# One pipeline for MLP, routing and experts, with 32-row TensorE tiles and one gate multiplication per pair of quads

## The edit

The MLP phase and the expert phase become one phase, `rows_phase`, with one pipeline of 19 iterations and no barrier inside. In the first 8 iterations the MLP of pair i runs beside the normalisation of pair i-1 and the choice of experts of pair i-2, whose gates are kept for all pairs. From iteration 8 on the experts, the addition, the blur and the projection run on pairs i-8, i-9, i-10 and i-11, beside the last two pairs' routing.

Further:

- `weigh` is one operation of 128x1024 for both PSUM banks, and `gate` writes both banks after it; before, each bank had its own 128x512 operation and its own semaphore.
- `share` has 16 tiles of 32 rows x 32 columns with 256 moving columns, instead of 4 tiles of 64x64 with 512. The blur has tiles of 32 rows x 128 columns with 256 moving columns, instead of 64x128.
- Biases of the experts and the router are folded into the weights with the mean of the rows (`mix`, and a bias of 1.0 in `keep_xT`), so that the matmuls of `add_biases`, the transposes of the gates for them and four operations of VectorE per pair are gone. Rows are scaled by the reciprocal deviation on GpSimd before the transpose.
- The rows' gain and bias after the MLP's norm, and the centring of rows before the last norm, move from VectorE to ScalarE and to GpSimd.
- Transposed rows are stored with unbroken copies. The recurrence reads them with strides and writes its result into `H2`.

```diff
-def mlp_phase(core, w, d, blur, select, ident16, banks, XA, H2):
...
-def expert_phase(core, w, blur, select, ident16, banks, H2, X2T, XN3T, stats):
+def rows_phase(core, w, d, blur, select, ident16, banks, XA, H2, XN3T, stats):
...
+        def four_banks():
+            return banks[:, 0:2, :, 0:256]
+        def in_four(buf):
+            return buf[:, :].rearrange("p (a b n) -> p a b n", a=2, b=2)
...
         def stages(i):
-            return [p if 0 <= p < PAIR else None for p in (i, i - 1, i - 2, i - 3)]
+            return [p if 0 <= p < PAIR else None for p in (i, i - 1, i - 2, i - PAIR, i - PAIR - 1, i - PAIR - 2, i - PAIR - 3)]
...
+                def up(g):
+                    q, k = g // 4, g % 4
+                    if k == 0:
+                        pe.wait_ge(s["uT_kept"], q + 1)
+                    if g >= 3:
+                        pe.wait_ge(s["gelu_done"], g - 2)
+                    pe.matmul(bank(1 + g % 3), w["w1"][:, k * P:k * P + P], half(hnT, q % 2), start=True, stop=True)\
+                      .then_inc(s["up_done"], 1)
+                def down(g):
+                    q, k = g // 4, g % 4
+                    pe.wait_ge(s["gelu_done"], g + 1)
+                    if k == 0 and q >= 2:
+                        pe.wait_ge(s["x1_done"], q - 1)
+                    for t in range(T):
+                        at = (g % 4) * W + t * P
+                        mm = pe.matmul(bank(4 + q % 2)[:, t * D:t * D + D], mid[:, at:at + P], w["w2"][:, k * D:k * D + D],
+                                       start=(k == 0 and t == 0), stop=(k == 3), skip_group_check=True)
+                    mm.then_inc(s["down_done"], 1)
...
                 def gate(p, e):
+                    if p == 0 and e == 0:
+                        pe.wait_ge(s["x1_done"], QUADS)
+                        pe.wait_ge(s["select_cast"], 1)
                     if e == 0:
                         pe.wait_ge(s["parts_kept"], p + 1)
+                    pe.wait_ge(s["weighed"], E * p + e)
                     for l in range(2):
-                        pe.wait_ge(s[f"weighed{l}"], E * p + e)
-                        pe.matmul(bank(4 + l), select[:, e * P:e * P + P], half(pT[:, p % 2, :], l), start=True, stop=True)\
-                          .then_inc(s[f"spread{l}"], 1)
+                        mm = pe.matmul(bank(4 + l), select[:, e * P:e * P + P], pT[:, p * N2 + l * W:p * N2 + l * W + W],
+                                       start=True, stop=True)
+                    mm.then_inc(s["spread"], 1)
                 def share(p, e):
-                    pe.wait_ge(s["weighed0"], E * p + e + 1)
-                    pe.wait_ge(s["weighed1"], E * p + e + 1)
-                    for jp in range(2):
-                        r = slice(64 * jp, 64 * jp + 64)
-                        for l in range(2):
-                            mm = pe.matmul(bank(2 + jp)[64 * l:64 * l + 64, :], w["experts"][r, e * P + 64 * jp:e * P + 64 * jp + 64],
-                                           half(yb[r, e % 2, :], l), start=False, stop=(e == E - 1), skip_group_check=True)
+                    if p == 0 and e == 0:
+                        pe.wait_ge(s["gelu_done"], STEPS)
+                    if e == 0 and p:
+                        pe.wait_ge(s["mo_kept"], p)
+                    if e == 0 and p >= 2:
+                        pe.wait_ge(s["x2_kept"], p - 1)
+                    pe.wait_ge(s["weighed"], E * p + e + 1)
+                    for t in range(T):
+                        for j in range(PPT):
+                            r = slice(32 * j, 32 * j + 32)
+                            src = yb[r, (e % 2) * N2:(e % 2) * N2 + N2].rearrange("p (l t n) -> p l t n", l=2, t=T)[:, :, t, :]
+                            mm = pe.matmul(bank(j)[32 * t:32 * t + 32, 0:256], w["mix"][r, e * C:e * C + C], src,
+                                           start=(e == 0), stop=(e == E - 1), skip_group_check=True)
                     mm.then_inc(s["shared"], 1)
-                def turn_m(p):
...
+                def blur_rows(p, last):
+                    pe.wait_ge(s["mo_kept"], last)
                     pe.wait_ge(s["b_normed"], 2 * p + 2)
+                    if p == 0:
+                        pe.wait_ge(s["blur_set"], 1)
                     for j in range(PPT):
-                        for jp in range(2):
-                            for k in range(2):
-                                r = slice(64 * k, 64 * k + 64)
-                                src = xb[r, :].rearrange("p (q j c) -> p q j c", j=PPT, c=C)[:, :, j, :]
-                                pe.matmul(bank(6 + k)[:, jp * 2 * P:jp * 2 * P + 2 * P], blur[r, (j * 2 + jp) * P:(j * 2 + jp + 1) * P],
-                                          src, start=(j == 0 and jp == 0), stop=False, skip_group_check=True)
-                    for jp in range(2):
-                        for j2 in range(2):
-                            for k in range(2):
-                                r = slice(64 * k, 64 * k + 64)
-                                src = x2a[r, :].rearrange("p (q j c) -> p q j c", j=PPT, c=C)[:, :, 2 * jp + j2, :]
-                                mm = pe.matmul(bank(6 + k)[64 * j2:64 * j2 + 64, jp * 2 * P:jp * 2 * P + 2 * P], ident[r, 64 * k:64 * k + 64],
-                                               src, start=False, stop=(jp == 1), skip_group_check=True)
+                        for k in range(4):
+                            r = slice(32 * k, 32 * k + 32)
+                            src = xb[r, :].rearrange("p (l j n) -> p l j n", l=2, j=PPT)[:, :, j, :]
+                            pe.matmul(bank(k)[:, 0:256], blur[r, j * P:j * P + P], src, start=(j == 0), stop=False,
+                                      skip_group_check=True)
+                    for j in range(PPT):
+                        for k in range(4):
+                            r = slice(32 * k, 32 * k + 32)
+                            src = x2a[r, :].rearrange("p (l j n) -> p l j n", l=2, j=PPT)[:, :, j, :]
+                            mm = pe.matmul(bank(k)[32 * j:32 * j + 32, 0:256], ident[r, 32 * k:32 * k + 32], src,
+                                           start=False, stop=True, skip_group_check=True)
                     mm.then_inc(s["blurred"], 1)
...
+                for i in range(2 * PAIR + 3):
+                    a, f, g, m, n, b, c = stages(i)
+                    if a is not None:
+                        turn_u(2 * a + 1)
+                        for k in range(8):
+                            if k == 4 and a + 1 < PAIR:
+                                turn_u(2 * a + 2)
+                            if k == 6 and g is not None:
+                                turn_parts(g)
+                            if k == 7 and f is not None:
+                                turn_e(f)
+                            if 8 * a + k + 2 < STEPS:
+                                up(8 * a + k + 2)
+                            down(8 * a + k)
+                        if f is not None:
+                            route(f)
                     if m is not None:
                         gate(m, 0)
+                    if n is not None:
+                        turn_m(n, c)
+                    if b is not None:
+                        blur_rows(b, min(b + 2, PAIR))
+                    if m is not None:
+                        gate(m, 1)
                     if c is not None:
+                        turn_r(c, n)
                     if m is not None:
                         share(m, 0)
                         gate(m, 2)
                         share(m, 1)
                         gate(m, 3)
+                    if b is not None:
+                        turn_x2(b, n, c)
+                    if m is not None:
                         share(m, 2)
                         gate(m, 4)
                         share(m, 3)
+                        gate(m, 5)
+                    if a is None and g is not None:
+                        turn_parts(g)
+                    if a is None and f is not None:
+                        turn_e(f)
+                    if c is not None:
+                        project(c, b)
                     if m is not None:
                         share(m, 4)
                         gate(m, 6)
                         share(m, 5)
+                    if a is None and f is not None:
+                        route(f)
                     if m is not None:
                         gate(m, 7)
                         share(m, 6)
                         share(m, 7)
...
+                def keep_xT(p):
+                    act.wait_ge(s["e_turned"], p + 1)
+                    act.wait_ge(s["u_res"], 2 * p + 2)
+                    act.activation(XA[:, p * N2:(p + 1) * N2], both_banks(6), ACT.Copy, bias=1.0).then_inc(s["e_kept"], 1)
...
+                def center_e(p):
+                    pool.wait_ge(s["e_mean"], p + 1)
+                    if p:
+                        pool.wait_ge(s["e_turned"], p)
```

(121 more changed lines are left out.)

737 lines of the change are left out of this document (330 added, 407 removed).

## What the kernel has to compute

```python
x = x + L0_conv(_ln_c(x))        # patch embedding, attention, then h + gelu(LN(h) @ w1 + b1) @ w2 + b2
t = _to_tokens(x)                # one token of 32 channels per pixel
t = t + L0_ffn(_ln_t(t))         # router: softmax over 8 experts, best 2, renormalised;
                                 # each token: sum over its 2 experts of p * (x @ expert_w[e] + expert_b[e])
x = _from_tokens(t, x)
x = x + L1_conv(_ln_c(x))        # 5x5 blur of every channel
t = _to_tokens(x)
t = t + L1_ffn(_ln_t(t))         # y[n] = sigmoid(batchnorm(x @ W.T)[n] + y[n-1] @ V.T), 64 steps
x = _from_tokens(t, x)
```

## The kernel as it stood

| | before |
|---|---|
| median of 3 runs | 862.21 us (860.23 to 862.54) |
| profiled execution, own time | 863.07 us |
| profiled execution, span | 861.2 us |
| mean granted TensorE clock | 0.876 of full |
| busy share PE / weight load / DVE / ACT / POOL | 76% / 52% / 66% / 37% / 24% |

### One profiled run, no edit

One profiled execution on the slowest core, in us unless ns is written; L12 is line 12 of the kernel. 1 busy time (PEld: TensorE's weight loads), 2 busy tenths in 40 slices (PEclk: granted clock), 3 DMA queues, 4 the chain that ended last, 5 costly groups with the idle time before them and its releaser, 6 DMA issues. The chain is left out here.

```text
span 861.2 us, 13851 instructions
## 1 busy us (share of the span) xinstructions
PE 656.6 (76%) x4971; PEld 452.1 (52%) x4971; DVE 567.4 (66%) x1662; ACT 315.3 (37%) x729; POOL 205.0 (24%) x205
## 2 busy tenths in 40 slices
PE   3496686968678573999997478787797787854998
PEld 3374564747466452678766325344444344332786
DVE  3777869587786737754513588988987988522332
ACT  2152343434234331531452112444334344334455
POOL 0222232232323214044121112314313142121000
PEclk9696967789597776999999599999998999986999
DMA  6200000000000001000000000000000000000111
GB/s 233 117 2 1 2 0 0 0 0 0 0 0 2 1 0 50 2 1 0 0 0 0 0 1 1 1 1 1 1 2 1 1 1 2 1 1 0 50 74 74
DMA packets 2782, 13.37 MB, mean 16 GB/s; under 512 B 304, under 2 KB 560, under 8 KB 1968
## 3 DMA queue, kind: packets, MB, share of 16 engines
q1 hardware_dynamic: 2736, 12.77, 3.9%
HBM read 8.57 MB, written 4.19 MB: 15 GB/s over the span
## 5 line engine op out<-in xcount | busy, mean ns | idle before, releaser
L1293 DVE TENSOR_TENSOR e_yb<-banks,e_xnT 128x512 f32<-128x512 f32 x128 | 81.8, 683 | 26.4 <-PE banks L945 26.4
L238 PE MATMUL banks<-pack,a_xc 128*128 128x128 f32 x128 | 27.0, 363 | 77.5 <-DVE a_xc L541 64.7
L756 ACT ACTIVATE m_mid<-banks,pack 128x512 f32<-128x512 f32 x64 | 44.0, 687 | 76.3 <-PE banks L739 76.3
L955 PE MATMUL banks<-e_yb,pack 64*64 64x512 f32 x512 | 71.1, 626 | 0.0
L238 PEld LDWEIGHTS banks<-pack,a_xc 128*128 128x128 f32 x128 | 19.3, 184 | 82.3 <-DVE a_xc L541 69.4
L745 PEld LDWEIGHTS banks<-pack,m_mid 128*128 128x128 f32 x512 | 57.8, 192 | 1.9 <-issue 1.9
L745 PE MATMUL banks<-pack,m_mid 128*128 128x128 f32 x512 | 57.8, 274 | 0.0
L945 PE MATMUL banks<-e_pT,select 128*128 128x512 bf16 x128 | 44.2, 397 | 17.5 <-DVE e_yb L1293 16.2
L739 PE MATMUL banks<-m_hnT,pack 128*128 128x512 f32 x128 | 56.0, 595 | 0.0
L410 ACT ACTIVATE a_xnT<-banks,pack 128x256 f32<-128x256 f32 x32 | 16.3, 559 | 86.7 <-PE banks L238 86.7
L1460 DVE TENSOR_TENSOR XA<-XA,Y 128x128 f32<-128x128 f32 x64 | 18.7, 292 | 40.9 <-ACT Y L1426 40.9
(11 more groups left out here) (238 smaller groups left out, 1532.2 us busy)
## 6 DMA issues: line engine op xcount, KB each, us to landing
XA<-in_x SPq DMA_DIRECT2D x4, 1024.0 KB, 4.7
out<-XA SPq DMA_DIRECT2D x7, 512.0 KB, 2.6
pack<-in_pack SPq DMA_DIRECT2D x1, 1547.5 KB, 6.6
pack<-in_pack SPq DMA_DIRECT2D x1, 1062.0 KB, 5.7
pack<-in_pack SPq DMA_DIRECT2D x1, 579.0 KB, 3.2
select<-in_select SPq DMA_DIRECT2D x1, 512.0 KB, 4.0
dist<-in_dist SPq DMA_DIRECT2D x1, 512.0 KB, 4.9
out<-XA SPq DMA_DIRECT2D x1, 384.0 KB, 3.1
```

Source lines behind the costliest of these rows:

```text
L238: mm = pe.transpose(dst[:, t * P:t * P + P], src[:, t * P:t * P + P], ident)
L756: act.activation(mid[:, l, k * W:k * W + W], banks[:, l, 1 - k % 2, :], ACT.Gelu, bias=w["b1"][:, k:k + 1]).then_inc(s["gelu_done"], 1)
L955: mm = pe.matmul(bank(2 + jp)[64 * l:64 * l + 64, :], w["experts"][r, e * P + 64 * jp:e * P + 64 * jp + 64], half(yb[r, e % 2, :], l), sta ...
L1293: dve.tensor_tensor(half(yb[:, e % 2, :], l), bank(4 + l), half(xnT[:, p % 2, :], l), ALU.mult)\
```

## Timing with the edit

Change in run time: +3.2%.

| | before | after |
|---|---|---|
| median of 4 runs | 862.3 us | 888.0 us |
| profiled execution, own time / span | 863.07 / 861.2 us | 888.16 / 886.4 us |
| mean granted TensorE clock | 0.876 | 0.834 |
| busy PE / DVE / POOL | 656.6 / 567.4 / 205.0 us | 621.6 / 564.7 / 238.1 us |

The kernel became slower: the ratio on record is 1.0324, with a 95% interval of 1.0255 to 1.0393 (the two medians alone give 1.030). TensorE is busy for 35 us less, VectorE for 3 us less, and the span is 25 us longer. So the time went into waits. The slices of the page after the change show it: where the MLP had 9 for PE, there are 6 to 9, and where the experts had mostly 8 and 9 for DVE, there are mostly 5 to 7.

A forecast was written before the change was run, and what follows sets the result against it. It took TensorE to bound the MLP, VectorE the experts, with every engine half idle between. From 862 us, -30 - 63 + 50 = -43 us, rounded up a little for stalls, gave 820 us, range 792 to 845 us.

The forecast's parts named there:

- third term: MLP stretch: routing moves in, VectorE rises to some 19 us, 20 to 21 us per pair instead of 14, 50 us more.
- second term: Expert stretch: iterations lose the routing, 25 us per pair instead of 32.9, 63 us less over 8 pairs.
- first term: Between MLP and experts: the drained stretch of 30 us goes, since the first pair's gates are ready before the MLP ends.
- The rival: Expert stretch: latency-bound iteration, spread, multiply, share in turn, 31.5 us per pair, gain only 11 us, 871 us; slower: chance 0.07.

## Looking back

### Why the prediction was wrong

The prediction was 820 us, 43 us less than before; the kernel took 888.0 us against 862.3, 3.0% more by these medians. It had three terms and left the rest of the kernel as it was. Its signs were right for each term, its sizes were not, and all three misses point the same way.

**The third term failed most: routing inside the MLP.** The prediction said that the MLP would take 20 to 21 us per pair instead of 14, because TensorE's and VectorE's work per pair would be about equal, some 19 us each; that was 50 us more in all. It took 25.9 us per pair (first `w1` to last `w2` matmul: 207.6 us against 117.9), 90 us more. The sums of busy time came near: in that stretch TensorE was busy for 19.9 us per pair, at a granted clock of 0.90, and VectorE for 17.0, where the prediction had 19; its norms, slower beside GpSimd (30.7 us for 56), are in that. What failed was the step from work to time. Of the 90 us, about 41 are TensorE's longer busy time, which the term had; the other 48 or so are idle time of TensorE, which had none before, and for which the term left 1 to 2 us per pair. The routing's operations stand in the same in-order queues as the MLP's, and the two engines took turns: TensorE waited 16 us in front of the gate transposes for VectorE and GpSimd to deliver the gates, and 23 us for the normed rows, while VectorE waited 55 us in all for the last `w2` matmuls of a pair. With the routing left out altogether the same pair-wise MLP took 126.2 us, so 81 of the 90 us are the routing's. With only the gate transposes put off to the next iteration the stretch fell to 191.4 us.

**The second term was a third too large: the experts.** The prediction took 25 us per pair instead of 32.9, a gain of 63 us: 17.4 us of VectorE's work without any routing, and 7.6 us for the spreading matmuls that the common handover of both PSUM banks exposes. It was 27.4 us per pair, a gain of 43.5 us. The exposure itself was within that price: VectorE waited 45 us for the spreading matmuls, 5.7 us per pair. (It was still avoidable in part: with a handover per bank it waited 25 us, and the kernel got back 19.0 us.) What the term left out were two other things. First, the routing of the last two pairs still runs in this stretch: VectorE was busy for 18.3 us per pair, and the kernel without routing took 195.3 us for the stretch, 24.4 per pair, just under the 25 forecast. Second, a wait that was not seen at all. The pipeline now adds the experts' output of one pair in the same iteration in which the pair before is blurred, into the one buffer that the blur is still reading. VectorE stood there six times for up to 3.2 us, 19.5 us in all. With two buffers the kernel got back 17.9 us.

**The first term was 7 us too large.** The drained stretch between the phases did go, but it was 25.5 us from the last `w2` matmul to the first multiplication, not 30, and 2.7 us are left.

**What held.** The 32-row tiles cost nothing that the trace shows: at full clock the 32 passes of one expert took 0.71 us against 1.09 us for the eight 64x64 passes, where the prediction had them stay near 1.11, and all of them together were busy for 53.5 us against 71.1. The Trainium skill says under "TensorEngine Tiling (Array Packing)", Key Properties, that different tiles can load weights and multiply in parallel; the trace agrees, since one such pass is recorded with a median of 0.40 us. VectorE's 128x1024 multiplication took 1.222 us, where the prediction had 1.225. The tail and the recurrence grew by 4.7 us together, where it took them as unchanged.

**The rival.** The way to the other side that the prediction named was an expert iteration bound by latency, 31.5 us per pair and 871 us. The kernel ended on that side but for another reason. The experts got faster, to 27.4 us per pair; the MLP stretch lost more than they gained.

**The main cause** of the loss is that the joined pipeline turned work into waits. Routing in the MLP's queues cost 81 us there, while taking it out of most of the expert stretch and of the drain ahead of it, with the cheaper tiles, gave back 66 us. Three waits that the change introduced decide the sign: the gate transposes ahead of the pair's last MLP matmuls (10.5 us back when they alone were put off), the common handover of the banks (19.0 us) and the single buffer shared with the blur (17.9 us). None of these alone made the kernel faster than the one before. With all three gone and everything else left as changed, the kernel took 0.970 (0.9635 to 0.977) of the time of the kernel before, and 53.7 us less than the changed kernel from the first `w1` matmul on. That is still well short of the gain forecast for the MLP: its stretch was 191 us, some 65 us over the 126 us without routing. About 35 of these 65 us are TensorE's own longer busy time (157 us against 123), the rest is idle time that is not settled in detail. Putting the norm ahead of the routing in VectorE's queue took only 3 us off it and moved the waits to GpSimd; whether less work on GpSimd, or its collisions with VectorE taken away, would free the stretch was not tried. Nor does any kernel here separate what the lower granted clock itself costs (0.82 in the expert stretch, where the kernel before had 0.97).

### What to carry to other kernels

When work is moved into the idle time of another stage, add up not only each engine's work but the loop: follow one result through the in-order queues to the operation that needs it in the next iteration, and ask what stands ahead of it. An operation whose input is late belongs behind everything that the next iteration needs. Merging two operations into one saves their fixed cost (64 x 1.222 against 128 x 0.683 us of multiplication, 9 us) but gives up the overlap of the two halves, which was worth 19 us, and when two stages of a pipeline change places, every buffer between them has to be checked for who still reads it.

### What the runs showed of the hardware

VectorE's norm of 128x128 fp32 with a per-row scale takes far longer beside GpSimd. Four of them took 2.69 us while GpSimd scaled rows, and 1.12 us when it did not. The timeline after the change, and that with the norm ahead of the routing:

```profile
399.21 2.69 DVE L1237 TENSOR_SCALAR f_hn<-H,f_mv,f_rs 128x128 f32<-128x128 f32 x4
399.26 2.05 POOL L1131 TENSOR_TENSOR f_xe<-f_xe,f_rs 128x512 f32<-128x512 f32 x2 [4.99 <-DVE f_rs L108]
```

```profile
414.41 1.12 DVE L1245 TENSOR_SCALAR f_hn<-H,f_mv,f_rs 128x128 f32<-128x128 f32 x4
```

An operation of 8 columns took 1.13 us instead of 0.17 us: it began at 419.68 us, 0.17 us after a residual operation of GpSimd of 1.27 us, and both ended at 420.8 us. The Trainium skill states in "SBUF — State Buffer", Who interferes with whom, that VectorE in a two-port mode and GpSimd exclude each other for a whole instruction; the trace agrees so far as the small operation ended with GpSimd's; in which mode VectorE ran no row shows. 56 norms of the MLP stretch were busy for 30.7 us, where 48 took 12.6 us before. The scaling that was moved to GpSimd is not the only operation that does it: in the kernel without routing, where GpSimd has only the residuals there, four norms beside them took 2.97 us too.

Reading fp32 spread over the buffer, no two elements nearer than 64 bytes, went with longer operations on both engines. In the recurrence, VectorE's addition of 128x128 and TensorE's projecting pass now read rows spread over the buffer:

```profile
L1460 DVE TENSOR_TENSOR XA<-XA,Y x64: 291/293/294, 802.0 to 858.8; 128x128 f32<-128x128 f32 x64
...
L1401 PE MATMUL banks<-XN3T,r_wxsT x124: 275/328/483, 800.0 to 854.7; 128*128 128x128 f32 x120, 128*128 128x256 f32 x4
```

```profile
L1549 DVE TENSOR_TENSOR H<-XA,Y x64: 369/372/376, 826.6 to 883.9; 128x128 f32<-128x128 f32 x64
```

The addition went from 293 to 372 ns and the median pass from 328 to 416 ns (L1491, 393/416/777 ns after the change), at a granted clock of 0.99 and 0.98. The addition's target moved to another buffer as well; no run changes the stride alone. Little of it reached the end: the recurrence took 1.6 us more. The Trainium skill's "SBUF — State Buffer", under Door 1: The DMA port swizzle, describes lines of 16 bytes and a price for each access to a new line; the trace agrees in kind.
